# Moving the subtraction for the output projection's low weight parts from VectorE to GpSimd

### What does this kernel compute?

```python
core = _gqa(q, k, v).reshape(b, s, nh * d)
xout = _gqa(qx, kx, vx).reshape(b, s, nh * d)
cat = jnp.concatenate([core, xout], axis=-1)
catq = _div_clamp_fp8(cat, proj_smooth)
return jnp.einsum('bsi,oi->bso', catq, wproj) * (proj_in_scale * proj_w_scale)
...
x = x + _L0_xattn_ref(_layernorm(x, axis=-1), ctx_2048, ...)
x = x + _L0_ffn_ref(_layernorm(x, axis=-1), L0_ffn_gate_w, L0_ffn_w1, L0_ffn_w2, L0_ffn_w3)
```

### What does the change do?

The function `output_low_parts` moves from VectorE's program to GpSimd's, with the same operands, wait and signal. On VectorE it came behind the quantisation in a slot; on GpSimd it stands last in the slot, behind the probability multiply and the power of -0.5 for the normalisation.

```diff
--- VectorE
-            def output_low_parts(u):
-
-                dve.wait_ge(s.wp_hi_ok, u + 1)
-                nc.vector.tensor_tensor(wp_lo[:, u, :, :], wp_whole(u), wp_hi[:, u, :, :], ALU.subtract).then_inc(s.wp_lo_ok, 1)
...
-                if isinstance(b, int) and 0 <= NU * b + u - W_OUT - 1 < NU:
-                    output_low_parts(NU * b + u - W_OUT - 1)
--- GpSimd
+            def output_low_parts(u):
+
+                pool.wait_ge(s.wp_hi_ok, u + 1)
+                nc.gpsimd.tensor_tensor(wp_lo[:, u, :, :], wp_whole(u), wp_hi[:, u, :, :], ALU.subtract).then_inc(s.wp_lo_ok, 1)
...
+                if isinstance(b, int) and 0 <= NU * b + u - W_OUT - 1 < NU:
+                    output_low_parts(NU * b + u - W_OUT - 1)
```

### What does the profiler show before the change?

How to read it: one execution, slowest core, us unless ns; L and a number is a source line. 1 busy time by engine, 2 the same in 40 slices (tenths; PEclk the granted TensorE clock), 3 DMA queues, 4 the chain that set the end, 5 groups by cost and what they waited for, 6 DMA issues and landing times. The chain is left out here.

```text
span 1086.9 us, 23400 instructions
## 1 busy us (share of the span) xinstructions
PE 950.6 (87%) x6578; PEld 724.7 (67%) x6579; DVE 888.8 (82%) x2330; ACT 839.8 (77%) x2284; POOL 540.3 (50%) x467
## 2 busy tenths in 40 slices
PE   1579999999999999999999999999967279999990
PEld 0257787877778787777778787777756146666660
DVE  6999999999999999999999999999998624444434
ACT  4789998989999898989989898998985234444440
POOL 3555556565656656565665656566452302222220
PEclk9689999999999999999999999999998589999995
DMA  9500200000000000000000000000243211111107
GB/s 352 241 1 2 97 31 11 7 15 0 15 5 10 10 5 15 0 15 1 14 10 5 15 0 15 0 15 10 79 160 122 59 50 59 58 58 58 58 35 237
DMA packets 25577, 52.84 MB, mean 49 GB/s; under 512 B 3408, under 2 KB 19024, under 8 KB 23344
## 3 DMA queue, kind: packets, MB, share of 16 engines
q1 hardware_dynamic: 19696, 40.38, 10.8%
q0 software_dynamic: 3408, 9.34, 2.4%
q10 hardware_dynamic: 2432, 2.63, 0.7%
HBM read 40.90 MB, written 13.42 MB: 50 GB/s over the span
## 5 line engine op out<-in xcount | busy, mean ns | idle before, releaser
L921 POOL TENSOR_TENSOR sfac<-svar,neghalf 128x6 f32<-128x6 f32 x128 | 254.9, 1991 | 180.1 <-DVE svar L752 178.8
L356 PE MATMUL ps_qkv<-w_parts,xq 128*128 128x512 f16 (+1 forms) x1024 | 194.1, 334 | 23.1 <-DVE w_parts L600 13.8
L525 ACT ACTIVATE pp<-ps_s,nmax 128x128 f32<-128x128 f32 x512 | 185.7, 406 | 18.5 <-DVE nmax L735 16.1
L913 POOL TENSOR_TENSOR pp<-pp,rinv 128x512 f32<-128x512 f32 x128 | 134.1, 1048 | 124.8 <-DVE rinv L731 124.4
L356 PEld LDWEIGHTS ps_qkv<-w_parts,xq 128*128 128x128 bf16 x1024 | 101.8, 100 | 80.7 <-issue 28.7
L388 PE MATMUL ps_y<-wp_parts,catq 128*128 128x256 f16 x1024 | 136.1, 277 | 3.4 <-DVE catq L798 3.4
L338 PE MATMUL ps_s<-qkT 128*128 128x128 f32 x1024 | 137.0, 277 | 0.0
L400 PE MATMUL ps_o<-pT,vv 128*128 128x256 f32 x512 | 133.4, 383 | 0.2 <-DVE yb L740 0.2
L338 PEld LDWEIGHTS ps_s<-qkT 128*128 128x128 f32 x1024 | 126.1, 194 | 0.2 <-issue 0.2
L553 ACT ACTIVATE qkT<-ps_qT,lnq 128x512 f32<-128x512 f32 x128 | 103.9, 812 | 28.7 <-PE ps_kT L415 28.7
L525 ACT ACTIVATION_READ_ACCUMULATOR pp<-ps_s,nmax 128x1 f32 x512 | 122.8, 244 | 0.0
(11 more groups left out here) (170 smaller groups left out, 2038.4 us busy)
## 6 DMA issues: line engine op xcount, KB each, us to landing
w_raw<-in_wup SPq DMA_DIRECT2D x8, 1024.0 KB, 4.8
w_parts<-in_wunit SPq DMA_DIRECT2D x7, 1024.0 KB, 10.4
t_xg<-rows SPq DMA_DIRECT2D x39, 129.0 KB, 2.0
t_yy<-ybuf SPq DMA_DIRECT2D x16, 256.0 KB, 4.3
wp_parts<-in_wpunit SPq DMA_DIRECT2D x7, 512.0 KB, 16.6
ctx_raw<-in_ctxT SPq DMA_DIRECT2D x16, 128.0 KB, 2.1
wp_raw<-in_wdown SPq DMA_DIRECT2D x4, 512.0 KB, 4.6
w_raw<-in_wdown SPq DMA_DIRECT2D x4, 512.0 KB, 3.7
```

The lines of the kernel that those rows point to most:

```text
L356: last = nc.tensor.matmul(dst, xq[:, version, c, :], wt[:, u, c, lo:lo + w], start=(c == 0 and half == 0), stop=(c == KC - 1 and half == 1))
L525: last = nc.scalar.activation(pp[:, k % 2, j, :], ps_s[:, j * P:(j + 1) * P], ACT.Exp, bias=nmax[:, k % 2, j:j + 1], scale=1.0, accum_out= ...
L913: nc.gpsimd.tensor_tensor(pp[:, k % 2, :, :], pp[:, k % 2, :, :], rinv[:, k % 2, :].unsqueeze(2).to_broadcast([P, UH, P]), ALU.mult).then_ ...
L921: nc.gpsimd.tensor_tensor(sfac[:, k % 2, :], svar[:, :], neghalf[:, :], ALU.pow).then_inc(s.fac, 1)
```

### How long did it take before?

| | |
|---|---|
| median of three runs | 1090.3 us (1089.92 to 1090.64) |
| the profiled execution | 1088.7 us, span 1086.9 us |
| TensorE (PE) busy | 950.6 us, 87% |
| VectorE (DVE) busy | 888.8 us, 82% |
| ScalarE (ACT) busy | 839.8 us, 77% |
| GpSimd (POOL) busy | 540.3 us, 50% |

### What did the forecast say?

With ScalarE, VectorE and TensorE nearly full while the pipeline fills, GpSimd's longer slots were to cost +3.4 us, less some 0.5 us from VectorE: +2.9 us, giving 1093.2 us, range 1089.8 to 1097.0 us.

### Did it help?

The edit hardly moved the run time (+0.26%).

The changed kernel takes 1092.69 us (median of 11 runs, 1091.54 to 1094.75) against 1090.12 us (1089.27 to 1091.40) for the kernel before: ratio 1.0026, 95% interval 1.0017 to 1.0035. The profiled execution took 1092.69 us, its span is 1090.8 us; VectorE is busy for 885.7 us and GpSimd for 555.6 us, 15.3 us more than before.

The account below looks back on a forecast made before the run.

Parts of the forecast that it names:

- longer GpSimd slots: Slots 7 to 14, about 83 to 128 us: eight slots take 53.6 us instead of 50.2 us, +3.4 us.
- The subtraction takes 3.0 us: Each 128x1024 subtraction on GpSimd: 3.0 us, four times a 128x256 one of 0.76 us; 2.1 us the least.
- VectorE's relief: Eight subtractions, 9.7 us, leave VectorE while the pipeline fills; ScalarE has no idle time, so only some 0.5 us is gained.
- The other side: If GpSimd's subtraction takes only 2.1 us, GpSimd has room, VectorE's relief counts by 1 us: 1089.3 us.

### Why the prediction's time was right and half of its reasons were wrong

The forecast was 1093.2 us, within 1089.8 to 1097.0; the time is 1092.69 us, 2.6 us slower than before. The sum came out right by luck: the price that it put on longer GpSimd slots (+3.4 us) was mostly not paid, and a price that it did not have, waits of VectorE behind GpSimd's subtraction, stood in its place.

**The main cause, which the prediction did not have.** While GpSimd's subtraction runs, it holds up bf16 steps of VectorE whose inputs all lie in SBUF. In slot 7 the quantisation of the next batch's input took 2.48 us in place of 0.55, and TensorE waited 1.78 us for it; in slot 13 the rounding constants took 2.24 us in place of 0.43, so that the power of the next slot started 1.72 us behind its old place (126.37 against 124.65 us), after 1.04 us one slot earlier (118.71 against 117.67 us). With only these two subtractions put back on VectorE, 1.41 of the 2.10 us lost in the slots were gone (0.69 us left); with only these two on GpSimd, 1.67 us were lost. With GpSimd kept busy just as long in slot 7, but by powers on few elements, the step took 0.55 us and the slot lost 0.20 us, not 0.93.

What the held-up step of slot 13 costs shows further on. In the changed kernel the late power made the subtraction of slot 14 late, and that the next multiply, for which TensorE waited 0.40 us. From the scores of slot 10 to those of slot 29 the changed kernel lost 0.89 us. With the subtractions of slots 7 and 13 alone on GpSimd it was 0.92 us, at other places, and with all but these two on GpSimd 0.27 us: by these traces the step costs some 0.6 us either way.

The trace of the kernel before could have warned of it. GpSimd's subtraction for the context at 95.47 us, from which the prediction took its 0.76 us, already holds up a VectorE step that starts beside it: the quantised attention output takes 0.78 us there, in place of 0.41 to 0.43 us in the other slots up to 140 us.

```profile
95.47 0.76 POOL L925 TENSOR_TENSOR ctx_lo<-ctx_raw,ctx_hi 128x256 f16<-128x256 f32 x1
95.73 0.78 DVE L798 TENSOR_TENSOR catq<-ya,ym 128x512 bf16<-128x512 bf16 x1
```

The Trainium skill says in "SBUF — State Buffer", "Who interferes with whom", that GpSimd shares a port pair with VectorE, held by whoever starts first for the whole instruction; that tensor_scalar in a two-port mode needs it, and tensor_tensor with both inputs in SBUF beside a GpSimd instruction that reads SBUF, while tensor_reduce does not. The trace agrees for the subtraction: the held-up steps end within 0.5 us of its end, and the row sum that ran beside the subtraction of slot 8 took its usual 0.94 us; the mode of a step stands in no trace. It does not agree for the power, which reads SBUF too: a quantisation with two inputs that started 0.24 us behind a power of 1.50 us took its usual 0.55 us, and the measurement decides.

**The subtraction takes 3.0 us.** It took 2.12 to 2.31 us. The estimate multiplied a 128x256 subtraction of 0.76 us by four; the 2.1 us from the 128x512 multiply, which the prediction gave only as the least, was close. The Trainium skill's "GPSIMD Engine Reference", section 3.1, has 4497 ns for a float32 add of 2048 elements; half of that is an estimate of 2.25 us, and the trace agrees.

**Every slot grows from 6.27 us on average to 6.6 us, because GpSimd has too much to do in it.** This step failed. An ordinary GpSimd slot held 1.03 + 1.97 + 2.30 = 5.3 us of work, the multiplies between 97 and 117 us followed each other after 5.83 us on average (5.85 us before), and the five slots from the scores of slot 10 to those of slot 15 lost 0.18 us together. In the changed kernel a late multiply cost time by itself in one place, behind slot 8, where GpSimd also makes the next input's power (0.67 us): there TensorE waited 1.34 us for it against 0.79 us before, and while it ran it held up VectorE's clamp (1.07 us in place of 0.28). With the two subtractions of slots 7 and 13 back on VectorE, that place and the slots up to 29 still lost the 0.69 us. So the length of GpSimd's slot has a price, but it is a third of the loss and not all of it.

**VectorE's relief is worth some 0.5 us, and 1 us at most.** Nothing contradicts it, and no run measured it alone: VectorE's busy time fell from 14.69 to 11.94 of 15 us between 100 and 115 us, ScalarE stayed at 15.00, and the slots there became no shorter as a whole.

**The other side.** It was said that with a subtraction of 2.1 us the kernel would take 1089.3 us. The condition nearly came true (2.1 to 2.3 us) and the kernel was slower all the same, because the length was not the main price.

What stays open: the kernel with only the slot 7 and slot 13 subtractions on GpSimd was timed at 1.0004 of the kernel before (0.9995 to 1.0013), less than the 1.67 us in its slots would give, 1.0015. With these two held back until VectorE's step was done, the slots lost 1.33 us, and the ratio was 1.0013 (1.0003 to 1.0024). So the shares of the two prices, held-up steps and late multiplies, rest on single traces. The stretch from the last output projection to the fourth tile of the experts was 1.5 to 2.3 us longer in all seven other traces than in that of the kernel before, whatever the change, and what sets it was not looked into.

### What carries over to other kernels?

Before moving an elementwise operation to GpSimd, look at what VectorE does at the very moment it will run, not only at GpSimd's idle time: a bf16 step on SBUF that started just behind the subtraction here lasted as long as it did. If such a step feeds TensorE, as the quantised input does here, leave that one operation where it was; holding it back helps only if no other such step of VectorE comes next and GpSimd's next operation does not become late by it. Here neither the stretch behind slot 7 nor the one behind slot 13 got shorter by it. Read the gain and the loss slot by slot from a fixed instruction, since a stretch near the end moved by 1.5 to 2.3 us here without regard to the change; and read more than one trace, since the second one of the changed kernel lost 3.29 us in the slots where the first lost 2.10.

### What did the runs show that was not expected?

- A wait of TensorE can cost more than its length. After waits of 2.10 us and 2.08 us the granted clock was 0.52 (87.1 to 90.4 us of the second trace of the changed kernel) and 0.61 (93.6 to 97.7 us of the kernel before with two idle powers on GpSimd), that is mostly 1.2 GHz, and in the first of these twelve projection products took 3.50 us; after a wait of 1.78 us in the first trace of the changed kernel it stayed at 1.00 and they took 1.91 us.
- A power of 128x6 elements on GpSimd took 1.97 to 2.18 us in its place in the slot, but 1.32 to 1.50 us directly behind another one and 2.39 or 2.40 us behind a 128x1 power; the quantisation that started beside one took its usual 0.55 us.
- GpSimd's 128x512 multiply holds VectorE up as well when it comes late: the clamp that it met took 1.07 us (at 92.61 us) and 0.55 us (at 131.20 us) in place of 0.28 in the changed kernel, and 1.16 us with the two subtractions put back on VectorE.
